# Layer 2's weight fold moved into the quantised feed-forward stage of the layer before

**Profiler page.** The page is one execution under the profiler, slowest core; times in us unless marked ns, Lnnn a source line. Parts: engine busy times, 40 slices in busy tenths (PEclk is TensorE's granted clock), DMA queues, the critical chain, the costliest instruction groups (busy, mean ns, idle before and its releaser), DMA issues. The chain is left out here.

```text
span 1487.2 us, 27490 instructions
## 1 busy us (share of the span) xinstructions
PE 1444.1 (97%) x9366; PEld 1209.9 (81%) x9384; DVE 1064.9 (72%) x2311; ACT 923.1 (62%) x1924; POOL 640.4 (43%) x755
## 2 busy tenths in 40 slices
PE   9999999999999999879999999999999999999997
PEld 8888888888888887639978888888888888778886
DVE  5677877666767678798566666666767676776887
ACT  4666666666666665496456666666666666556663
POOL 1333344343433334556023434343333333455885
PEclk9999999999999999999999999999999999999999
DMA  7655544444444442300055444444444444320011
GB/s 226 192 178 161 165 132 153 137 145 144 140 146 138 153 130 85 91 1 1 12 183 165 135 157 133 157 129 161 134 159 132 154 129 151 109 79 8 29 35 43
DMA packets 202786, 182.70 MB, mean 123 GB/s; under 512 B 12368, under 2 KB 201808, under 8 KB 202640
## 3 DMA queue, kind: packets, MB, share of 16 engines
q1 hardware_dynamic: 202080, 180.91, 38.7%
q10 hardware_dynamic: 576, 0.13, 0.1%
HBM read 95.74 MB, written 85.25 MB: 122 GB/s over the span
## 5 line engine op out<-in xcount | busy, mean ns | idle before, releaser
L1131 POOL TENSOR_TENSOR PN<-E,RC 128x512 f32<-128x512 f32 x378 | 331.2, 904 | 491.9 <-DVE RC L1089 491.9
L1038 DVE TENSOR_REDUCE MX<-pS 128x6 f32<-128x462 f32 (+1 forms) x384 | 222.6, 580 | 265.4 <-PE pS L657 265.4
L772 ACT ACTIVATE G<-pP 128x308 f32<-128x308 f32 (+1 forms) x488 | 208.9, 428 | 226.8 <-PE pP L525 226.5
L695 PE MATMUL pO<-work,PT 128*128 128x128 f32 (+1 forms) x2560 | 328.3, 276 | 4.1 <-ACT PT L856 4.1
L657 PE MATMUL pS<-G,XT 128*128 128x462 f32 (+1 forms) x768 | 321.0, 507 | 0.0
L695 PEld LDWEIGHTS pO<-work,PT 128*128 128x128 f32 (+1 forms) x2560 | 307.7, 192 | 8.4 <-issue 5.8
L847 ACT ACTIVATE E<-E 128x462 f32<-128x462 f32 (+1 forms) x384 | 209.6, 546 | 136.5 <-DVE E L1048 128.2
L523 PE MATMUL pP<-Chi,Ahi 128*128 128x308 f32 x496 | 235.2, 474 | 1.4 <-ACT G L772 1.2
L1048 DVE TENSOR_TENSOR E<-pS,MX 128x462 f32<-128x462 f32 (+1 forms) x384 | 223.6, 582 | 8.9
L856 ACT ACTIVATE PT<-pT 128x512 f32<-128x512 f32 (+1 forms) x384 | 200.2, 522 | 30.2 <-PE pT L680 28.7
L1086 DVE TENSOR_REDUCE SM<-E 128x16 f32<-128x1232 f32 (+1 forms) x144 | 184.8, 1290 | 44.7 <-ACT E L847 43.6
(11 more groups left out here) (241 smaller groups left out, 2032.7 us busy)
## 6 DMA issues: line engine op xcount, KB each, us to landing
values<-ST SPq DMA_DIRECT2D x256, 256.0 KB
work<-values SPq DMA_DIRECT2D x512, 128.0 KB
values<-ST SPq DMA_DIRECT2D x64, 208.0 KB
work<-values SPq DMA_DIRECT2D x128, 104.0 KB
C<-in_ctx SPq DMA_DIRECT2D x32, 154.0 KB
X<-in_x SPq DMA_DIRECT2D x16, 256.0 KB, 5.0
out<-s_O SPq DMA_DIRECT2D x16, 256.0 KB, 2.3
work<-in_L_xattn_Wq SPq DMA_DIRECT2D x2, 512.0 KB, 5.9
```

What stands on the lines that cost most here:

```text
L695: last = nc.tensor.matmul(pO[:, 0:CH], PT[0:rows, c, :], V[(t - 1) % VRING][0:rows, tile, CH * hh:CH * hh + CH], start=c == 0, stop=c == C ...
L772: return nc.scalar.activation(G[0:live, g % 2, :, head, :], bank[0:live, 0:KEYCOLS].rearrange("p (b k) -> p b k", k=KEYS), ACT.Copy)
L1038: nc.vector.tensor_reduce(MX[:, h0:h1], pS[u][:, 0:(h1 - h0) * KEYS].rearrange("p (h k) -> p h k", k=KEYS), X_AXIS, ALU.max).then_inc(max_ ...
L1131: nc.gpsimd.tensor_tensor(out, e, scale, ALU.mult).then_inc(prob_ready, 1)
```

**Timings so far.**

| what | before |
|---|---|
| device time, median of 3 runs (lowest to highest) | 1488.27 us (1488.05 to 1488.7) |
| span of the profiled execution | 1487.2 us (its own device time is not recorded apart) |
| instructions | 27490 |
| PE (TensorE matmul) busy | 1444.1 us, 97% |
| DVE busy | 1064.9 us, 72% |
| ACT busy | 923.1 us, 62% |
| POOL busy | 640.4 us, 43% |
| granted TensorE clock in 40 slices | 9 tenths or more in all |
| DMA | 182.70 MB, mean 123 GB/s |

**Task.**

```python
x = x + tanh(g_xattn[0]) * L0_xattn(layernorm(x), ctx_1024, Wq, Wk, Wv, Wo, bo)
x = x + tanh(g_ffn[0])   * L0_ffn(layernorm(x), W_in, b_in, W_out, b_out)
x = x + tanh(g_xattn[1]) * L1_xattn(layernorm(x), ctx_1024, mask, Wq, Wkv, Wout, b_out)
x = x + tanh(g_ffn[1])   * L1_ffn(layernorm(x), W_fc, W_proj)     # spiking, 5 steps

# L0_ffn: 8-bit weights, 16-bit activations; each scale is a maximum over a whole tensor
x_sim      = quantize_a16(x)                  # scale 32767 / max|x|
hidden     = gelu(x_sim @ W_in_sim + b_in)
hidden_sim = quantize_a16(hidden)             # scale 32767 / max|hidden|: the second maximum
out        = hidden_sim @ W_out_sim + b_out

# L1_xattn: 16 heads of 64, 77 keys
q = x @ Wq.T; k, v = split(context @ Wkv.T)
out = (softmax(where(mask, q @ k.T / 8, -max)) @ v) @ Wout.T + b_out
```

**Modification.**

`fold_weights` is kept for layer 1 alone (`fold_first_weights`). For layer 2 its work is put into `quantised_ffn`, and the fold's block goes. Wout is transposed by TensorE after the last up projection, and the products of the fold are made before and after the matmul that spreads the second maximum, in the place of filler matmuls (19 and 12 before, 9 and 5 now). Bhi, Blo, the context buffers and the bias rows lie in the memory of HID's groups 0 to 5, so that their writing waits until those groups are consumed: ACT writes Bhi after groups 3 to 6 of the down projection, DVE writes Blo after groups 6 to 9, POOL clears the context buffer in one piece (DVE did it in four) after group 6 is consumed, the context is then loaded, and TensorE transposes context groups 0 and 1 ahead of groups 10 and 11 of the down projection. POOL tiles them whole, which in layer 2 it did in two parts, the second in the attention.

```diff
+CONTEXTS_AT, FREED = (10, 11), 6
...
+def fold_pair(nc, banks, hd, half):
+
+    for j in range(4):
+        for odd in range(2):
+            rows = slice(64 * odd, 64 * odd + 64)
+            last = nc.tensor.matmul(banks[odd][:, j, :], hd["v"][rows, 4 * half + j, :], hd["o"][rows, 4 * half + j, :],
+                                    start=True, stop=True)
+    return last
+
+
+def value_weights_hi(nc, p, bank, half, odd):
+    return nc.scalar.activation(p["Bhi"][:, places(1, half, odd), :], bank[:, :, :], ACT.Copy)
+
+
+def value_weights_lo(nc, p, bank, half, odd):
+    heads = places(1, half, odd)
+    return nc.vector.tensor_tensor(p["Blo"][:, heads, :], bank[:, :, :], p["Bhi"][:, heads, :].bitcast(F32), ALU.subtract)
...
-def quantised_ffn(nc, p, w, next_w, next_loaded, spiking):
+def quantised_ffn(nc, p, w, HID, next_w, next_loaded, ctx, ctx_dram, mask, spiking):
...
+        raw = raw_weights(p, next_w)
+        heads_first = HALVES[:, 1, 1024:2048].rearrange("p (j c) -> p j c", c=128)
+        hd = {"v": raw["v"].rearrange("p (j c) -> p j c", c=CH), "o": heads_first}
...
+        turn_banks = [b[:, :].rearrange("p (j c) -> p j c", c=128) for b in pX]
+        fold_banks = [b[:, :].rearrange("p (j c) -> p j c", c=128) for b in (pU[2], pU[3], pX[0], pX[1])]
...
+            sp.dma_start(next_borow[:, :], next_w["bias"].partition_broadcast(128)).then_inc(next_bias_in, 16)
+            sp.dma_start(mask["M8"][:, :], next_w["mask"].rearrange("o (b k) -> (o b) k", k=KEYS)).then_inc(m_in, 16)
+            for g in range(CTX):
+                sp.wait_ge(padded, 1)
+                load_context(sp, ctx, ctx_dram, g)
+            sp.wait_ge(bias_made, 1)
+            sp.dma_start(p["bias"], mask["MB"][:, :, :].rearrange("b h k -> b (h k)")).then_inc(p["bias_sent"], 16)
+            sp.wait_ge(p["bias_sent"], 16)
...
+            pool.wait_ge(hq_ready, GROUP + FREED)
+            nc.gpsimd.memset(ctx["C"][:, :, :, :], 0.0).then_inc(padded, 1)
+            for g in range(2):
+                tile_context(nc, pool, ctx, g)
...
-            spare = pX[1][:, 0:128]
-            keep_busy(nc, p, spare, 19)
+            pe.wait_ge(next_loaded["o"], 16)
+            for half in range(2):
+                for j in range(4):
+                    c = 4 * half + j
+                    last = nc.tensor.transpose(turn_banks[half][:, j, :], raw["o"][:, 128 * c:128 * c + 128],
+                                               p["ident"][:, :])
+                last.then_inc(o_turned, 1)
+            pe.wait_ge(gelu_done, (GROUPS - 1) * FC + 2)
+            spare = pU[1][:, 0:128]
+            keep_busy(nc, p, spare, 9)
+            pe.wait_ge(next_loaded["v"], 16)
+            pe.wait_ge(gelu_done, GROUPS * FC)
+            pe.wait_ge(o_out, 1)
+            fold_pair(nc, fold_banks[0:2], hd, 0).then_inc(v_folded, 1)
             pe.wait_ge(step_, RANGE + SCALE + 1)
-            across(1)
-            keep_busy(nc, p, spare, 12)
+            across(1, pU[0])
+            pe.wait_ge(o_out, 2)
+            fold_pair(nc, fold_banks[2:4], hd, 1).then_inc(v_folded, 1)
+            keep_busy(nc, p, spare, 5)
             for g in range(GROUPS):
+                if g in CONTEXTS_AT:
+                    n = CONTEXTS_AT.index(g)
+                    pe.wait_ge(ctx["c_in"][n], 16)
+                    pe.wait_ge(blo_out, 3 + n)
+                    turn_context(nc, p, ctx, pX[n], n)
...
+            act.wait_ge(next_gate_in, 16)
+            nc.scalar.activation(p["gate"][:, :], next_gcol[:, :], ACT.Tanh).then_inc(next_tanh, 1)
...
+            for half in range(2):
+                act.wait_ge(o_turned, half + 1)
+                nc.scalar.activation(heads_first[:, 4 * half:4 * half + 4, :], turn_banks[half],
+                                     ACT.Copy).then_inc(o_out, 1)
...
+                if g == 1:
+                    act.wait_ge(v_folded, 2)
                 if g >= 2:
                     act.wait_ge(down_ready, g - 1)
                 nc.scalar.activation(HQ[g % 2][:, :, :], HID[:, g, :, :], ACT.Copy, bias=-ROUND).then_inc(hq_ready, 1)
+                if 3 <= g < 7:
+                    half, odd = (g - 3) // 2, (g - 3) % 2
+                    act.wait_ge(hq_ready, GROUP + 3)
+                    value_weights_hi(nc, p, fold_banks[g - 3], half, odd).then_inc(bhi_out, 1)
+                if g - 1 in CONTEXTS_AT:
+                    n = CONTEXTS_AT.index(g - 1)
+                    act.wait_ge(ctx["ct_turned"], n + 1)
+                    act.wait_ge(hq_ready, GROUP + FREED)
+                    context_hi(nc, ctx, pX[n], n)
...
+                if 6 <= g < 10:
+                    half, odd = (g - 6) // 2, (g - 6) % 2
+                    dve.wait_ge(bhi_out, g - 5)
+                    value_weights_lo(nc, p, fold_banks[g - 6], half, odd).then_inc(blo_out, 1)
+                if g == 10:
+                    dve.wait_ge(m_in, 16)
+                    dve.wait_ge(hq_ready, GROUP + FREED)
+                    nc.vector.tensor_scalar(mask["MB"][:, :, :],
+                                            mask["M8"][:, :].unsqueeze(1).to_broadcast([BATCH, HEADS, KEYS]),
+                                            MASKED, -MASKED, ALU.mult, ALU.add).then_inc(bias_made, 1)
+                if g == 11:
+                    dve.wait_ge(next_tanh, 1)
+                    dve.wait_ge(next_bias_in, 16)
+                    nc.vector.tensor_scalar(p["gbias"][:, :], next_borow[:, :], p["gate"][:, 0:1], None, ALU.mult)
+                if g - 3 in CONTEXTS_AT:
+                    n = CONTEXTS_AT.index(g - 3)
+                    dve.wait_ge(ctx["chi_out"], n + 1)
+                    context_lo(nc, ctx, pX[n], n)
...
+            G, ST = keys_and_values(f, 0)
+            attention(nc, p, 0, ctx, G, ST, a["ctx_1024"], w[0], loaded[0], ffn)
+
+        mask = {"M8": sb("M8", [BATCH, KEYS], U8)}
+        first = -(-nc.sbuf_base // 32) * 32
+        halves(s, 1, ("Bhi", "Blo"))
+        ctx = context_buffers(nc, s, 1)
+        mask["MB"] = sb("MB", [BATCH, HEADS, KEYS])
+        HID = nc.alloc_sbuf_tensor_at("HID", [128, GROUPS, FC, 512], F32, offset=first)
+        with ExitStack() as f:
+            f.enter_context(nc.sbuf_tensor("HID_end", [128, first + 4 * GROUPS * FC * 512 - nc.sbuf_base], U8))
+            quantised_ffn(nc, p, ffn, HID, w[1], loaded[1], ctx, a["ctx_1024"], mask, spiking)
+        halves(s, 1, ("Ahi", "Alo"))
+        G, ST = keys_and_values(s, 1)
+        early = spiking_buffers(nc, s, G, ST, ctx)
+        attention(nc, p, 1, ctx, G, ST, a["ctx_1024"], w[1], loaded[1], None, early, spiking)
+        spiking_ffn(nc, p, spiking, out, early)
```

More of the change, by code:

```diff
@@ L150, in places @@
     return slice(8 * half + odd, 8 * half + 8, 2) if n == 0 else slice(2 * odd + half, HEADS, 4)
-def fold_weights(nc, p, layer, w, loaded, ctx, ctx_dram):
-    turn = "v" if "v" in w["turn"] else "o"
+def fold_pair(nc, banks, hd, half):
[5 more added lines that the diff above has]
+    return last
@@ L160, in fold_weights, with fold_first_weights @@
+def value_weights_hi(nc, p, bank, half, odd):
[3 more added lines that the diff above has]
+    return nc.vector.tensor_tensor(p["Blo"][:, heads, :], bank[:, :, :], p["Bhi"][:, heads, :].bitcast(F32), ALU.subtract)
+def fold_first_weights(nc, p, w, loaded, ctx, ctx_dram):
     with ExitStack() as tmp:
         raw = raw_weights(p, w)
-        heads_first = tmp.enter_context(nc.sbuf_tensor(f"w_hd_{turn}{layer}", [128, INNER_CHUNKS, 128], F32))
@@ L163, in fold_weights @@
[L163 to L173, removed]
+        heads_first = tmp.enter_context(nc.sbuf_tensor("w_hd_v0", [128, INNER_CHUNKS, 128], F32))
@@ new lines, in fold_first_weights @@
+        hd = {"v": heads_first[:, :, :], "o": raw["o"].rearrange("p (j c) -> p j c", c=CH)}
+        gcol = tmp.enter_context(nc.sbuf_tensor("gcol0", [128, 1], F32))
+        borow = tmp.enter_context(nc.sbuf_tensor("borow0", [128, CH], F32))
+        banks = [tmp.enter_context(nc.psum_tensor(f"fold_bank0_{i}", [128, 4, 128], F32)) for i in range(4)]
+        turn_banks = [tmp.enter_context(nc.psum_tensor(f"turn_bank0_{i}", [128, 4, 128], F32)) for i in range(2)]
+        ctx_banks = [tmp.enter_context(nc.psum_tensor(f"ctx_bank0_{i}", [128, 512], F32)) for i in range(2)]
@@ L174, in fold_weights @@
+        sem = {n: tmp.enter_context(nc.semaphore(f"{n}_0")) for n in
                ("padded", "params_in", "turned", "turned_out", "folded", "hi_done", "lo_done", "gate_done")}
-        if layer == 0:
-            p["spent"] += [n.num for n in sem.values()]
+        p["spent"] += [n.num for n in sem.values()]
         block = tmp.enter_context(nc.Block())
@@ L180, in _ @@
         def _(sp):
[L181 to L184, removed]
+            load_weights(sp, p, w, loaded, "vo")
             for g in range(CTX):
@@ L187, in _ @@
                 load_context(sp, ctx, ctx_dram, g)
-                if layer == 0 and g == 1:
+                if g == 1:
```

(90 more changed lines are left out.)

**Estimate beforehand.** TensorE was taken to bound the kernel on both sides of the fold stage, small dependent steps inside it. -9.8 + 0.8 - 0.4 + 0.5 = -8.9 us, from 1488.27 to 1479.4 us, range 1477.3 to 1482.5 us.

**Outcome.** New time over old: 0.9935, so faster.

| | before | changed |
|---|---|---|
| device time, median (lowest to highest) | 1488.16 us (1487.65 to 1488.7, 4 runs) | 1478.5 us (1478.21 to 1478.75, 4 runs) |
| span of the profiled execution | 1487.2 us | 1476.9 us (its own device time 1478.68 us) |
| PE busy | 1444.1 us | 1436.5 us |
| instructions | 27490 | 27357 |

The ratio is 0.9935 with a 95% interval of 0.9923 to 0.9946, a gain of 9.7 us. The spans, one execution each, differ by 10.3 us. In the profiled execution of the changed kernel the device time is 1.8 us above the span; an estimate by the same 1.8 us puts the profiled execution of before at 1489.0 us, 0.8 us above its median, so the traces show a little more gain than the medians do.

A forecast was written before the change was run, and what follows sets the result against it.

The forecast's parts named there:

- What the stage was worth: Fold stage before layer 2's attention: only a chain of small dependent steps bounds it; without it the values start 9.8 us earlier.
- the term of the entry into the attention: Start of layer 2's attention: entering costs about what it does now, 1.13 us after the engine's last instruction.
- What came back: Layer 1's down projection: two sets of four context transposes between its groups, 0.49 us each at most, about +0.8 us together.
- its earlier start: Down projection, after the spreading matmul: 5 fillers in place of 12 may start it some 0.4 us sooner.
- The context's wait: Down projection's group 10: context ready about 716.1 us, TensorE there at 716.2 us; 0.5 us of waiting allowed.
- Contention: Down projection: ACT and DVE take on about 3 and 5 us in 57.3 us; TensorE shouldn't wait for them.
- The way to a slower kernel: Second maximum: changed filler halves the clock over a third of the down projection, +19 us, 1498 us; slower by over 0.2%: 0.03.

**Why the prediction was right.**

The main cause of the measured 9.7 us: layer 2's fold stage between layer 1's feed-forward stage and layer 2's attention, 10.78 us in the trace of before from the end of the feed-forward stage's last residual on DVE to the first product of layer 2's values, became 0.33 us, because all its work (weights, context, mask) now runs beside a down projection that TensorE fills by itself. The values start 10.45 us earlier in the trace; 0.34 us of that was there before TensorE reached any changed work. What TensorE took over in the down projection is 0.63 us.

- **What the stage was worth.** I took it that no engine bounded the stage but a chain of small dependent steps, and had the values start 9.8 us earlier. They started 10.45 us earlier. The mechanism was right; the term of the entry into the attention was mis-sized. I set the values at 739.5 us, about 1 us after the last residual, going by the 1.13 us of idle time ahead of TensorE's first instruction. That idle time begins at TensorE's own last instruction and holds its wait for the other engines; what the boundary itself took was 0.33 us from the last residual (738.50 to 738.83), and an empty block put in between added 0.39 us. In the changed kernel TensorE's row shows 1.11 us of idle time for that boundary of 0.33 us, with the empty block 1.50 us for 0.72.
- **Which chain it was.** The prediction named none, and the sum did not need one as long as all of them left. The trace of before shows it: SyncE waited 5.7 us for the mask's bias rows to land in DRAM, 6.2 us after their issue, and the attention began 0.4 us after that. The weights ended 0.71 us before the write landed and the context 1.11 us, the weights only because their second half stood behind the context's in the order of ACT and DVE. Put back alone, in a block of its own between the feed-forward stage and the attention, the mask's part made the stage 6.69 us long (1485.78 us), the weights' 6.39 us (1485.53 us) and the context's 8.88 us (1487.1 us). Less the 0.33 us of the boundary, that is 21.0 us of parts, where the stage of before cost 10.45 us more than that of the changed kernel. With the mask's part alone moved, the stage fell by just 2.24 us and the kernel took 1486.58 us; the other 8.2 us of the stage went only with the rest.
- **What came back.** For the two sets of context transposes I had +0.8 us; the down projection grew from 57.34 to 57.97 us, +0.63. For its earlier start, from fewer filler matmuls, I had -0.4 us; it began 0.62 us earlier. Of that, 0.34 us was there already when DVE began to quantise (678.34 in place of 678.68 us), in an execution whose feed-forward stage had begun 0.58 us earlier, so 0.28 us is left for the filler matmuls. That fillers count there was shown by putting seven back: the down projection began 1.51 us later and the kernel took 1480.29 us. Forecast for both terms was +0.4 us, and without that lead they measure +0.35. That they cancel in the trace is luck.
- **The context's wait.** I allowed 0.5 us for TensorE waiting for the context ahead of the down projection's group 10. There was none: POOL's clear took 1.81 us, the first load was issued at 710.59 us, and the transposes ran at 715.49 us straight behind group 9. How much was to spare the trace does not show.
- **Contention.** I had ACT and DVE take on about 3 and 5 us and TensorE not wait for them. They took on 3.0 and 4.0 us (and POOL 4.1) in the 58 us of the down projection, and no gap appeared on TensorE.
- **The way to a slower kernel**, a clock that falls to half around the second maximum, did not occur: the granted clock stayed at 1.00 from 672 to 739 us. No run took the fillers away, so whether they are needed for that is not shown. (The prediction says that half the clock "doubles the pace"; what its 19 us stand for is a doubled time.)

The sum was -8.9 us and 1479.4 us; the medians give -9.7 us and 1478.5 us. Term by term the trace gives -10.45 + 0.63 - 0.28 = -10.1 us, with the 0.34 us of lead left out; what the sum lacks against that is mostly the entry (0.65 us) and the wait that did not come (0.5 us). The remaining 0.4 us between this and the medians is within what single executions differ by (0.5 to 1.1 us from lowest to highest).

**What to carry to other kernels.**

A short stage between two full ones can be worth nearly all its length when everything in it leaves, and little when one part does: its chains run side by side. Expect from the last chain alone its lead over the next, and what the others gain when it no longer shares their engines and queues (here 0.7 and 1.4 us, in a kernel that became 1.6 us faster, for a part that cost 6.4 us when it stood there alone). What a part costs when put back alone is no measure of what moving it brings. Find the last chain by the last wait of every engine and queue, SyncE's included; a write to DRAM that the next stage's first products do not need held this one. And count a boundary from the end of the last instruction on any engine, not from the idle time of the engine that you watch.

**What the runs showed of the hardware.**

The same 308 KB write to DRAM landed 3.2 us after its issue when the mask's part ran alone in a block of its own, 5.1 us in the changed kernel, where it was issued 1.8 us after the first of four context loads of 154 KB, and 6.2 us before the change, where it was issued 3.2 us after the first of them. In the changed kernel issuing it alone took SyncE 1.65 us, in place of 0.50 us. The mask's load of 4.8 KB took 1.9 us alone and 3.0 us before. That the context loads cause the difference is likely, but no run separates them from the other transfers. The Trainium skill, "DMA: Bandwidth & Descriptors", section "Anatomy of one DMA — SWDGE (gpsimd) path", gives about 2.0 us fixed plus bytes / 436e3 us for a DMA of GpSimd's path; by that formula, which the page does not give for SyncE's queue, this write would take an estimated 2.7 us. The traces agree roughly with the write alone (3.2 us) and not with the shared ones (5.1 and 6.2 us), for which the formula has no term. When the mask's part was put back alone, the fillers meant to keep TensorE busy became the longest chain themselves: 34 of them took 7.83 us, and the stage waited 1.7 us for them after the write had landed.
